# Twenty zero matmuls ahead of W's scale and of the first product, with a reordered opening

**Trace summary.** The page is one execution under the profiler, slowest core; times in us unless marked ns, Lnnn a source line. Parts: engine busy times, 40 slices in busy tenths (PEclk is TensorE's granted clock), DMA queues, the critical chain, the costliest instruction groups (busy, mean ns, idle before and its releaser), DMA issues.

```text
span 1524.0 us, 22616 instructions
## 1 busy us (share of the span) xinstructions
PE 1469.4 (96%) x8856; PEld 766.4 (50%) x8856; DVE 677.9 (44%) x1548; ACT 557.2 (37%) x1007; POOL 106.4 (7%) x161
## 2 busy tenths in 40 slices
PE   3788999999999999999999999999999999999999
PEld 2445655656555555555555544444444444444444
DVE  5996567776876786778776410000000000000000
ACT  5776666465655565565555210000000000000000
POOL 0000001111111111121110000000000000000000
PEclk8898999999999999999999999999999999999999
DMA  9227556455544554564552493444344444434430
GB/s 331 92 71 254 196 198 244 155 174 188 201 159 141 203 188 151 177 197 162 172 189 111 146 348 128 128 128 124 120 126 128 128 128 128 122 122 126 128 125 28
DMA packets 89546, 242.47 MB, mean 159 GB/s; under 512 B 10306, under 2 KB 18242, under 8 KB 89186
## 3 DMA queue, kind: packets, MB, share of 16 engines
q1 hardware_dynamic: 79282, 209.50, 40.9%
q0 software_dynamic: 10160, 31.53, 7.1%
HBM read 135.74 MB, written 105.25 MB: 158 GB/s over the span
## 4 chain that ended last, share of the span: by engine, by line
PE 53%; DVE 1%; ACT 0%; DMA 0%; issue 0%; ACTq 0%; DVEq 0%
PE bank_x L676 16%; PE bank_z L676 14%; PE raw L676 11%; PE bank_y L676 6%; PE ps_ra L606 1%; PE bank_x L624 1%; PE raw L588 1%; PE bank_z L624 1%; PE bank_y L624 1%; PE raw L624 1%; DMA w_spill<-wall 0%; DVE x_ring L1273 0%; ACT wall L1045 0%; DVE comb L1357 0%; DVE wall L1475 0%
## 5 line engine op out<-in xcount | busy, mean ns | idle before, releaser
L676 PE MATMUL bank_x<-wall,comb 128*128 128x512 f16 x2280 | 512.2, 379 | 0.0
L676 PEld LDWEIGHTS bank_x<-wall,comb 128*128 128x128 f16 x2280 | 220.6, 98 | 257.4 <-issue 0.2
L676 PE MATMUL bank_z<-wall,comb 128*128 128x512 f16 x1536 | 344.7, 380 | 0.0
L676 PEld LDWEIGHTS bank_z<-wall,comb 128*128 128x128 f16 x1536 | 150.3, 98 | 178.5 <-issue 1.9
L1434 DVE SCALAR_TENSOR_TENSOR out_sb<-bank_z,back,out_sb 128x512 f32<-128x512 f32 x32 | 23.9, 748 | 426.7 <-PE bank_z L624 426.7
L676 PE MATMUL raw<-wall,comb 128*128 128x512 f16 x768 | 171.0, 379 | 0.0
L676 PE MATMUL bank_y<-wall,comb 128*128 128x512 f16 x744 | 170.1, 381 | 0.0
L676 PEld LDWEIGHTS raw<-wall,comb 128*128 128x128 f16 x768 | 75.1, 98 | 90.6
L676 PEld LDWEIGHTS bank_y<-wall,comb 128*128 128x128 f16 x744 | 70.8, 98 | 82.2 <-issue 1.0
L542 POOL DMA_DIRECT2D w_spill<-wall x112 | 75.8, 679 | 508.0 <-DVE wall L1475 501.8
L606 PE MATMUL ps_ra<-ra_parts,comb 128*128 128x136 f16 x1536 | 99.8, 227 | 6.4 <-DVE ra_parts L1519 6.0
(11 more groups left out here) (171 smaller groups left out, 1315.4 us busy)
## 6 DMA issues: line engine op xcount, KB each, us to landing
x_spill<-comb SPq DMA_DIRECT2D x105, 512.0 KB, 4.0
comb<-x_spill SPq DMA_DIRECT2D x105, 512.0 KB, 3.4
x_ring<-x SPq DMA_DIRECT2D x64, 512.0 KB, 5.6
out<-out_sb SPq DMA_DIRECT2D x111, 256.0 KB, 4.3
w_spill<-wall POOLq DMA_DIRECT2D x112, 128.0 KB, 2.6
wall<-w_spill SPq DMA_DIRECT2D x7, 2048.0 KB, 10.1
wall<-wT SPq DMA_DIRECT2D x8, 1024.0 KB, 10.8
wall<-wT POOLq DMA_DIRECT2D x8, 1024.0 KB, 7.1
```

The lines of the kernel that those rows point to most:

```text
L676: mm = nc.tensor.matmul(into[:], left, tile[:, right * NQ:(right + 1) * NQ], start=(opens and k == 0 and part + right == 0), stop=(k == KH ...
```

**Old kernel.**

- time, median of 3 runs: 1524.8 us (1523.8 to 1525.24)
- time of the profiled execution: 1525.77 us
- its span in the profile: 1524.0 us
- TensorE matmul busy: 1469.4 us (96%)
- VectorE busy: 677.9 us (44%)
- ScalarE busy: 557.2 us (37%)
- TensorE busy in 40 to 50 us, granted clock: 2.64 us, 0.84
- TensorE busy in 50 to 60 us, granted clock: 7.36 us, 0.63
- TensorE busy in 110 to 120 us, granted clock: 4.49 us, 0.77
- VectorE busy in 40 to 50, 50 to 60, 60 to 70 us: 9.86, 9.48, 10.00 us

**Reference program.**

```python
def reference(x, itok_B_0_15, itok_B_0_7, L0_cond_weights, L1_cond_W, L1_cond_Wr, L1_cond_A, L1_cond_B):
    def _L0_cond_ref(x, condition, weights):
        W = weights[condition]
        return jnp.einsum('bct,bcd->bdt', x, W)

    def _L1_cond_ref(x, language_ids, W, Wr, A, B):
        base = jnp.einsum('btd,od->bto', x, W)
        logits = jnp.einsum('btd,ed->bte', x, Wr)
        ...
        topw, topi = jax.lax.top_k(logits, 2)
        weights = jax.nn.softmax(topw, axis=-1)
        gates = jnp.sum(jax.nn.one_hot(topi, 8) * weights[..., None], axis=-2)
        h = jnp.einsum('btd,erd->bter', x, A)
        lora_out = jnp.einsum('bter,bte,eor->bto', h, gates, B)
        return base + 2.0 * lora_out
    x = x + _L0_cond_ref(x, itok_B_0_15, L0_cond_weights)
    x = x + _L1_cond_ref(x, itok_B_0_7, L1_cond_W, L1_cond_Wr, L1_cond_A, L1_cond_B)
    return x
```

**Patch.** A tile of zeros is added, and a helper `idle` that multiplies the constant `ones` by those zeros into a bank. Fourteen such matmuls follow `route(0)`, ahead of `turn_w(2)`, and six follow `spread_w(2)`, ahead of M1 of the first pair; they write zeros to `bank_z`, which M5 opens later. In the same change the hand-written orders of the first three pairs are rearranged on TensorE, ScalarE, VectorE and the DMA queue of SyncE; the core of it:

```diff
+            nc.gpsimd.memset(zeros[:], 0.0).then_inc(consts_made, 1)
...
+            def idle(into, count, opens=False):
+                for i in range(count):
+                    nc.tensor.matmul(into[:], ones[:], zeros[:, 0:1].to_broadcast([P, NQ]), start=opens and i == 0, stop=True,
+                                     skip_group_check=True)
...
TensorE
-            pe.wait_ge(consts_made, 3)
+            pe.wait_ge(consts_made, 4)
...
             spread_w(1)
+            layer0(1, (1,))
             route(0)
-            layer0(1, (1,))
+            idle(bank_z, 14, True)
             turn_w(2, 2, 0)
             spread_w(2)
-            product(0, 0, M1, {5: lambda: (layer0(1, (2,)), layer0(1, (3,)))})
-            product(0, 0, M2, {2: lambda: turn_gated(0, 2, 3), 4: lambda: route(1)})
-            product(0, 0, M6, {4: lambda: turn_gated(1, 2, 3)})
+            idle(bank_z, 6, True)
+            product(0, 0, M1, {1: lambda: layer0(1, (2,)), 4: lambda: turn_gated(0, 2, 3), 5: lambda: layer0(1, (3,))})
+            product(0, 0, M2, {4: lambda: route(1)})
+            product(0, 0, M6, {7: lambda: turn_gated(1, 2, 3)})
...
-            layer0(2, (3,))
-            product(0, 0, M3, {5: lambda: layer0(3, (0,))})
+            product(0, 0, M3, {4: lambda: layer0(2, (3,)), 5: lambda: layer0(3, (0,))})
             layer0(3, (1,))
             route(2)
             layer0(3, (2,))
...
ScalarE
             split_a1(0)
+            split_a()
             bound(0, 1, 2)
-            split_a()
             bound(1, 0, 2)
             split_wr()
             bound(2, 2, 2)
             bound(3, 3, 2)
             bound(4, 4, 2)
+            split_b()
             bound(5, 5, 2)
             bound(6, 6, 2)
             bound(7, 7, 2)
-            split_b()
             split_a2(0)
...
VectorE
             scale_w()
             make_t3(0)
+            make_s3(0)
             find_back(0)
             gates(0)
             make_t3(1)
-            make_s3(0)
             low_a21(0)
...
-            pieces(10, 1)
+            pieces(10, 2)
+            scale_x(2)
+            plain_x(2)
             finish11(0, 0)
-            plain_x(2)
-            pieces(11, 1)
-            scale_x(2)
             top_x(3)
...
DMA queue of SyncE
             load_chunk(5)
+            load_half(2, 1)
             load_chunk(7)
-            load_half(2, 1)
             load_half(3, 0)
             load_half(3, 1)
-            spill(0, S2)
             load_matrix(3)
-            store22(0, 0)
             load_matrix(4)
...
```

More of the change, by code:

```diff
@@ L96, in cond_resid_kernel @@
         w_most = sb("w_most", [P, 1], F32)
+        zeros = sb("zeros", [P, 2], BF16)
         ids = sb("ids", [P, 2, B], I32)
@@ L387, in _ @@
             load_chunk(0)
-            load_lang()
             load_chunk(4)
             load_b()
+            load_lang()
             load_chunk(1)
@@ L409, in _ @@
             spill(0, S1)
+            spill(0, S3)
             spill(0, A22)
+            spill(0, S2)
             load_half(4, 0)
-            spill(0, S3)
+            store22(0, 0)
+            load_half(4, 1)
+            store21(0, 0)
             spill_gated(0)
-            load_half(4, 1)
             spill(1, A11)
-            store21(0, 0)
-            spill(0, S4)
+            store12(0, 0)
             load_half(5, 0)
             load_matrix(5)
-            store12(0, 0)
+            spill(0, S4)
             spill(1, A22)
@@ L425, in _ @@
             load_half(6, 0)
+            store11(0, 1)
             spill(1, S3)
-            store11(0, 1)
             load_half(6, 1)
@@ L432, in _ @@
             load_matrix(7)
+            spill(1, S4)
             load_half(7, 1)
-            spill(1, S4)
-            load_matrix(8)
+            spill_gated(1)
             spill(1, S1)
-            spill_gated(1)
             load_half(8, 0)
             spill(2, A11)
+            spill(2, S3)
+            spill(2, S2)
             spill(2, A12)
-            spill(2, S2)
             store22(0, 1)
             spill(2, A22)
+            load_matrix(8)
             spill(2, S1)
@@ L447, in _ @@
             load_half(9, 0)
-            spill(2, S3)
             load_matrix(9)
+            store22(0, 2)
             spill_gated(2)
-            store22(0, 2)
             store11(0, 2)
@@ L455, in _ @@
             spill(2, S4)
+            spill(3, A22)
             spill(3, S3)
             store12(0, 2)
-            spill(3, A22)
             spill(3, S1)
+            spill(3, A11)
             spill(3, A12)
-            spill(3, A11)
             for p in range(LATER, NP - 1):
@@ L733, in spread_w @@
                                  ).then_inc(w_spread, 1)
-            pe.wait_ge(consts_made, 3)
+            pe.wait_ge(consts_made, 4)
             turn_x(0, 0, 0)
-            layer0(0, (0,))
+            layer0(0, range(0, 2))
             spread_x(0)
-            layer0(0, (1,))
+            layer0(0, (2,))
             turn_x(1, 0, 0)
             spread_x(1)
-            layer0(0, (2,))
             turn_w(0, 2, 0)
+            spread_w(0)
             layer0(0, (3,))
-            spread_w(0)
             layer0(1, (0,))
@@ L764, in _ @@
             layer0(3, (2,))
-            product(0, 1, M1, {3: lambda: layer0(3, (3,)), 6: lambda: turn_gated(2, 4, 3)})
-            product(0, 1, M2, {1: lambda: route(3), 3: lambda: turn_x(4, 3, 3), 5: lambda: (spread_x(4), turn_gated(3, 5, 3))})
-            product(0, 1, M6, {5: lambda: layer0(4, (0,))})
+            product(0, 1, M1, {6: lambda: layer0(3, (3,))})
+            product(0, 1, M2, {1: lambda: turn_gated(2, 4, 3), 2: lambda: route(3), 4: lambda: turn_x(4, 3, 3), 5: lambda: (spread_x(4), turn_gated(3, 5, 3))})
+            product(0, 1, M6, {6: lambda: layer0(4, (0,))})
             product(0, 1, M5, {4: lambda: turn_x(5, 4, 3), 5: lambda: (layer0(4, (1,)), spread_x(5), layer0(4, (2,)))})
@@ L772, in _ @@
             layer0(5, (3,))
-            turn_gated(4, 7, 3)
             product(0, 1, M3)
-            product(0, 2, M1, {5: lambda: layer0(6, (0,))})
-            route(5)
-            product(0, 2, M2, {1: lambda: (turn_x(7, 5, 3), layer0(6, (1,))), 2: lambda: spread_x(7), 7: lambda: layer0(6, (2,))})
+            product(0, 2, M1, {2: lambda: turn_gated(4, 7, 3), 7: lambda: route(5)})
+            product(0, 2, M2, {1: lambda: (turn_x(7, 5, 3), layer0(6, (0,)), layer0(6, (1,))), 2: lambda: spread_x(7), 7: lambda: layer0(6, (2,))})
             product(0, 2, M6, {3: lambda: layer0(6, (3,)), 4: lambda: turn_gated(5, 8, 3)})
@@ L781, in _ @@
             route(6)
-            layer0(7, (0,))
+            layer0(7, range(0, 2))
             spread_x(8)
-            layer0(7, range(1, 3))
-            product(0, 2, M4, {2: lambda: layer0(7, (3,)), 3: lambda: turn_w(3, 9, 6)})
-            product(0, 2, M3, {2: lambda: spread_w(3)})
+            product(0, 2, M4, {2: lambda: (layer0(7, (2,)), layer0(7, (3,))), 3: lambda: turn_w(3, 9, 6)})
+            product(0, 2, M3)
+            spread_w(3)
             for p in range(LATER, NP - 1):
@@ L901, in split_a1, with scale_a1 @@
                     nc.scalar.activation(high(j), tiles(into), ACT.Copy).then_inc(high_in[j], 1)
-            def scale_a1(j):
+            def scale_a1(p, j):
                 act.wait_ge(w_scale_in, 3)
@@ L1060, in _ @@
             bound(7, 7, 2)
-            split_b()
             split_a2(0)
-            scale_a1(A11)
+            scale_a1(0, A11)
             pieces(0, 1)
             exponentials(0)
-            scale_a1(A12)
+            scale_a1(0, A12)
             pieces(1, 1)
@@ L1100, in _ @@
             next_bound(1)
-            split_s2(1)
             split_gated(2)
             exponentials(3)
+            split_s2(1)
             snap1(0, 1)
@@ L1117, in _ @@
             finish21(0, 1)
+            split_x(6)
             split_s3(2)
-            split_x(6)
             next_bound(5)
@@ L1124, in _ @@
             split_gated(4)
+            split_s2(2)
             snap1(0, 2)
-            split_s2(2)
             next_bound(6)
@@ L1131, in _ @@
             split_a1(3, (A12,))
+            split_x(7)
             split_gated(5)
-            split_x(7)
             snap2(0, 2)
@@ L1143, in _ @@
             finish21(0, 2)
+            bound_x(9)
             split_s1(3)
-            bound_x(9)
             for p in range(LATER, NP - 1):
@@ L1606, in _ @@
                 nc.vector.tensor_scalar(minus, ident[:], -1.0, None, ALU.mult)
+            top_x(0)
             plain_x(0)
-            top_x(0)
             join_x(0)
@@ L1690, in _ @@
             make_s2(1)
+            low_s1(1)
             finish12(0, 0)
-            low_s1(1)
+            split_gated(2)
             gates(3)
-            split_gated(2)
             join_x(4)
             scale_x(4)
+            plain_x(4)
             split_gated(3)
             split_s2(1)
-            plain_x(4)
             make_s4(1)
@@ L1725, in _ @@
             split_s2(2)
```

(4 more changed lines are left out.)

**Outcome.** The kernel needs nearly the same time, 0.24% more.

The changed kernel takes 1529.36 us (median of 18 runs, 1525.92 to 1533.16) where the kernel before takes 1525.44 us (18 runs, 1522.61 to 1528.46). The ratio is 1.0024 with a 95% interval of 1.0017 to 1.0031: slower by 0.24%, or 3.7 us. The profiled execution of the changed kernel took 1533.16 us, the longest of its 18, so its span of 1531.4 us, 7.4 us above the span before, shows more than the typical loss; where a loss is read from its trace, other kernels are set beside it.

The account below looks back on a forecast made before the run. TensorE, busy 96% of the span, was taken as the bound, so time won in the opening lasts unless a later wait takes it. 1.5 us from M1 plus 2 from reordered waits gave 1524.8 - 3.5 = 1521.3 us, between 1516 and 1526.

Parts of the forecast that it names:

- Zero matmuls win 1.5 to 2.2 us of slow clock in M1: Opening, TensorE: zero matmuls in idle time keep the clock up or raise it sooner, winning 1.5 to 2.2 us in M1.
- 1.5 us of that reach the end: From M1 to the kernel's end: not all of M1's gain lasts, 1.5 us of it is counted in the total.
- The new orders win 2 us by shorter waits: Reordered waits: shortening waits that leave the clock down pays twice; 2 us is counted in the total.
- The 5.51 us wait: TensorE's wait ahead of the first layer, followed by eight matmuls in 2.04 us; cited as leaving the clock down.
- VectorE forward by about 1 us through the earlier split of A: Opening: splitting A ahead of the first bound uses ScalarE's idle time and may bring VectorE forward by about 1 us.
- The strongest way to slower: M1's fifth tile: TensorE waits 2.5 us for the gates, the lower clock costs another 1.7, time about 1529 us.

**Why the prediction was wrong.**

The main cause of the slower time is two of the new orders taken together: a moved slice of layer 0 on TensorE, and the new order of SyncE's DMA queue. SyncE's queue holds a burst of transfers: loads of x, stores of outputs, and spills, which are stores of the split activations for the second sweep. The burst waits for TensorE's last slice of layer 0 (the first layer's product) of batch 2, which the change moved from ahead of M3 into its tile 4; so it began 9.2 us ahead of GpSimd's 1 MB load of the next half of W instead of 11.8. The new order of SyncE also puts more spills into it. ScalarE's first use of W's load came 9.49 us after its issue instead of 7.68. The 139 us behind the first pair's end took 3.9 us more in the profile, which is of the longest run; in five kernels with part of the change, or with one spill moved, that were also slower by the runs they took 2.0 to 2.6 us more.

That these two edits are the cause is shown by putting them back. With both put back and all else kept, zeros included, the kernel took 1526.47 us against 1526.14 (ratio 1.0004, 0.9995 to 1.0013); with only SyncE's order put back it took 1529.3 against 1526.08 (1.0019, 1.0010 to 1.0028). That they act through the DMA engines is read from the traces. From 110 to 120 us these were busy 74% to 81% of the time in the four traces with both orders as before, and 96% to 100% in those with either one new. With only SyncE's order put back, ScalarE waited 4.18 us for W's load, VectorE 1.70 us for ScalarE and TensorE 1.75 us for VectorE; with the slice put back as well, ScalarE waited 0.17 us and the other two showed no wait there.

Three things stay open. How much each half weighs is rough: the new SyncE order alone gave 1.0013 (1.0003 to 1.0022) with a burst that was heavier but started 11.81 us ahead, as before; the moved slice alone gave 1.0005 with an interval from 0.9995 to 1.0014; and undoing the slice took 1.0020 to 1.0003 in one kernel and 1.0019 to 1.0004 in another. The moved slice alone made W's load as late (9.70 us), so a late load by itself isn't shown to cost 3 us. And in the whole change ScalarE also waited 1.86 us for a load of x at 122 us, where before it didn't wait; what the late loads of x and the late spills add there was not separated.

The Trainium skill says in "DMA: Bandwidth & Descriptors", section "Issuing engines are not separate DMA queues", that transfers started by the scalar, sync or GpSimd engine run on the same 16 DMA engines and interleave. The traces agree with it: from the issue of GpSimd's load to its first use passed 7.68 us before and 9.49 us after, with SyncE's burst later and heavier beside it.

Point by point:

- **Zero matmuls win 1.5 to 2.2 us of slow clock in M1, the first product.** Right in size: with the zero matmuls alone, M1's first ten matmuls took 5.21 us instead of 6.85, 1.64 us less. Their cost was put at 3.3 to 5.9 us for fourteen and 1.4 to 2.5 for six. It was 3.21 and 2.74, a little outside on both: the 0.42 us taken for one at half clock was a mean over nine matmuls of which some were faster, and at half clock one took 0.46. They did run in time that was idle, as foreseen.
- **1.5 us of that reach the end.** Wrong. The prediction said itself that TensorE will wait for VectorE sooner, and still counted 1.5 us. With the zeros alone M1 ended 1.98 us sooner, but the last matmuls of M2 came only 0.94 us sooner (72.69 against 73.63 us) because the route (the matmuls that choose the experts) ahead of them waited 0.88 us for VectorE, and the whole kernel took 1526.73 us against 1526.08 (1.0002, 0.9993 to 1.0011). Without the zeros the rest of the change was as slow as with them (1.0022 and 1.0024).
- **The new orders win 2 us by shorter waits.** This is the step that failed. The term had no row behind it. The 5.51 us wait that it leaned on stayed 5.51, the wait for x's maxima at 82 us grew from 1.81 to 2.36, and a new one of 1.74 us appeared at 215. In place of a gain of 2 us the new orders alone, with the zeros left out, took 1529.23 us against 1526.08 (1.0022, 1.0013 to 1.0031). The rearrangement of SyncE's queue was in the diff and was not costed at all, nor was the question of who waits for a slice of layer 0 that is moved.
- **VectorE forward by about 1 us through the earlier split of A.** Not in the profile of the whole change: W's maxima reached TensorE at 49.17 us, where before had 48.43. In six traces of other kernels with the new opening they came at 46.94 to 48.24, and in four with the old one at 48.08 to 48.43; so some of it is likely there, but one trace of each can't size it, and it did not reach the end.
- **The strongest way to slower: M1's fifth tile reached at 55.5 us, 2.5 us of waiting for the gates (the experts' weights), and the clock falling.** The time went to that side (1529 us was named, 1529.36 measured), but by another way, so the match of the number is luck. The gates were done at 58.65 us, TensorE turned them at 58.80, and no wait stood ahead of it. The 55.5 us was too early: eight matmuls of 0.46 us and the slice of layer 0 that the change puts ahead of M1's tile 1 (1.09 us) make 4.8 us, so from M1's old start at 52.71 the fifth tile comes at 57.5. In the traces with the new opening the longest wait for the gates was 0.38 us, and the two matmuls behind it took 1.02 us, as where there was no wait.

**What to carry to other kernels.**

When small work is moved on the busiest engine, look for every engine that waits on its semaphore; a DMA queue with a fixed order passes one late wait on to all the transfers behind it. A rearranged queue is to be read as bursts: when each starts, what is in it, and which load of another queue falls into it. Time won by a higher clock ahead of a stage that another engine paces can be given back at the next wait, as half of it was here (1.98 us at the end of M1, 0.94 at the end of M2), so it is counted only up to that wait.

**What the runs showed of the hardware that wasn't expected.**

Matmuls of ones by zeros are enough to bring the clock up: with only the zeros added, six of them took 2.74 us at half clock (0.46 each) ahead of M1, whose ten matmuls then took 5.21 us. In three kernels without zeros and with the old opening the ten took 6.72 to 7.35.

The same wait is followed by matmuls at either clock. In the main loop TensorE waits 2.65 to 2.66 us for ScalarE near 461 us; the twelve matmuls behind it took 0.83 us in the profile of before and 1.44 us in that of the changed kernel (first line before, second after, TensorE's timeline):

```profile
460.97 0.83 PE L588 MATMUL raw<-wc_parts,x_ring 128*128 128x128 f16 x12 [2.66 <-ACT full L897]
```

```profile
465.30 1.44 PE L590 MATMUL raw<-wc_parts,x_ring 128*128 128x128 f16 x12 [2.65 <-ACT full L902]
```

The code there is the same in both. In the traces of all eleven kernels this wait is there, and the twelve matmuls took 0.83 to 0.88 us in six of them and 1.30 to 1.44 in five. From M2's last matmuls ahead of this wait to those of the next pair, TensorE took 54.2 us in one and 55.6 in the other. Such differences are probably part of why 18 runs of the kernel before spread from 1522.61 to 1528.46 us: of 33 other runs of it, the four with a mean granted clock of 0.983 took 1527.97 to 1528.36 us and the one with 0.990 took 1523.22. One trace isn't enough to place 3 us.
